# Attention and mixture-of-experts layer on one core: last batch's normalisation moved up, last output projection in halves

## What was changed

In the step of batch 7 (b = B-1) DVE picks and normalises the first half of batch 7 before it forms x2 of batch 6; ACT copies that half between the exponentials of the second half, and PE issues its weighted values ahead of the output projection of batch 6. The output projection of batch 7 goes half by half (g outside, t inside), into t_ps in place of n_ps, and stands in PE's order before the transposes of z of batch 6. z of batch 7 is transposed into bank_b in place of bank_a. DVE's `base_mult` and `back_logits` of batch 6 go behind `back_mv` and `back_z` of batch 7, and POOL's `base_add` of batch 6 behind `back_scale` of batch 7.

```diff
-        def o_bank(b):
-            return n_ps[:, 0] if b == B - 1 else bank_a
+        def z_bank(b):
+            return bank_b if b == B - 1 else bank_a
+
+        def o_rows(b):
+            return t_ps[:, 0:T, 0:D] if b == B - 1 else bank_a[:].rearrange("p (t d) -> p t d", t=T)
...
 # POOL, loop over steps
-                if exists(b - 2):
+                if exists(b - 2) and b < B:
                     base_add(b - 2)
...
                     back_scale(b - 1)
+                if b == B:
+                    base_add(b - 2)
...
 # ACT, exponential(b, g)
+                    if j == 2 and (b, g) == (B - 1, 1):
+                        copy_values(b, 0)
...
 # ACT, loop over steps
-                if exists(b):
+                if exists(b) and b < B - 1:
                     copy_values(b, 0)
...
 # DVE, loop over steps
                     normalise(b - 1, 1)
+                if b == B - 1:
+                    pick(b, 0)
+                    normalise(b, 0)
...
-                if exists(b):
+                if exists(b) and b < B - 1:
                     pick(b, 0)
...
-                if exists(b):
+                if exists(b) and b < B - 1:
                     normalise(b, 0)
                 if b == B - 1:
                     pick(b, 1)
                     normalise(b, 1)
-                if exists(b - 1):
+                if exists(b - 1) and b < B - 1:
                     base_mult(b - 1)
                     back_logits(b - 1)
             last = B - 1
             back_x2(last)
             back_stats(last)
             back_mv(last)
+            base_mult(last - 1)
             back_z(last)
+            back_logits(last - 1)
             back_logits(last)
...
 # PE
+            def last_o():
+                for g in range(G):
+                    pe.wait_ge(e_o, G * (B - 1) + g + 1)
+                    for t in range(T):
+                        ins = mm(o_rows(B - 1)[:, t], o_t[:, g, t * P:(t + 1) * P], wo_sb[:, g],
+                                 start=g == 0, stop=g == G - 1)
+                ins.then_inc(p_o, 1)
...
 # PE, back_z(b)
-                wait(pe, e_lg, b)
+                if b < B - 1:
+                    wait(pe, e_lg, b)
+                else:
+                    pe.wait_ge(s_pick, 2 * G * B)
...
 # PE, back_logits(b)
                 pe.wait_ge(e_zt, b + 1)
+                if b == B - 1:
+                    pe.wait_ge(e_lg, b)
...
 # PE, loop over steps
                     scores(b + 1, 0)
-                if exists(b - 1):
+                if b == B - 1:
+                    weighted_values(b, 0)
+                if exists(b - 1) and b < B:
                     back_o(b - 1)
                 if exists(b + 1):
                     scores(b + 1, 1)
-                if exists(b):
+                if exists(b) and b < B - 1:
                     weighted_values(b, 0)
                 if b == B - 1:
                     weighted_values(b, 1)
+                    last_o()
```

More of the change, by code:

```diff
@@ L656, in z_transposed @@
                 wait(act, p_lg, b)
-                nc.scalar.copy(z_t[:].rearrange("p k s -> p (k s)"), bank_a[:]).then_inc(e_zt, 1)
+                nc.scalar.copy(z_t[:].rearrange("p k s -> p (k s)"), z_bank(b)[:]).then_inc(e_zt, 1)
             def xn_transposed(b):
@@ L878, in back_x2 @@
                 wait(dve, e_z, b)
-                V.tensor_tensor(x2[:], o_bank(b)[:].rearrange("p (t d) -> p t d", t=T), x_bo[:, b % 2], ALU.add).then_inc(e_x2, 1)
+                V.tensor_tensor(x2[:], o_rows(b), x_bo[:, b % 2], ALU.add).then_inc(e_x2, 1)
             def back_stats(b):
@@ L1413, in weighted_values @@
                 ins.then_inc(p_pv, 1)
+            def last_o():
[5 more added lines that the diff above has]
+                ins.then_inc(p_o, 1)
             def back_o(b):
                 pe.wait_ge(e_o, G * (b + 1))
[L1418 to L1421, removed]
-                    wait(pe, e_lg, b)
+                pe.wait_ge(e_q, G * min(b + 3, B))
+                wait(pe, e_lg, b)
                 for t in range(T):
                     for g in range(G):
-                        ins = mm(o_bank(b)[:, t * D:(t + 1) * D], o_t[:, g, t * P:(t + 1) * P], wo_sb[:, g],
+                        ins = mm(o_rows(b)[:, t], o_t[:, g, t * P:(t + 1) * P], wo_sb[:, g],
                                  start=g == 0, stop=g == G - 1)
@@ L1437, in back_z @@
                     for t in range(T):
-                        ins = tr(bank_a[:, k * S + t * P:k * S + (t + 1) * P], z[:, t, k * P:(k + 1) * P], ident[:])
+                        ins = tr(z_bank(b)[:, k * S + t * P:k * S + (t + 1) * P], z[:, t, k * P:(k + 1) * P], ident[:])
                 ins.then_inc(p_zt, 1)
```

## The program it belongs to

```python
x = x + xattn(layernorm(x), ctx, ctx, mask)     # 8 batches, 256 tokens, 77 context rows, 16 heads
x = x + ffn(layernorm(x))

def xattn(query, key, value, mask, ...):
    q, k, v = heads(query @ wq + bq), heads(key @ wk + bk), heads(value @ wv + bv)
    scores = where(mask == 0, -1e9, einsum('bhqd,bhkd->bhqk', q, k) / sqrt(16))
    out = einsum('bhqk,bhkd->bhqd', softmax(scores), v)
    return merged(out) @ wo + bo

def ffn(z, ...):
    logits = z @ Wr + br                         # 2048 tokens, 8 experts, best 2, capacity 320
    ...                                          # each expert: its 320 highest-weighted tokens
    y = gelu(xe @ W1 + b1) @ W2 + b2             # 256 -> 1024 -> 256
    return layer_norm(scatter_add(y * gate) + z) * gamma + beta
```

## The kernel as it stood

| what | before |
|---|---|
| median of 3 runs (lowest to highest) | 298.08 us (294.96 to 300.98) |
| the profiled execution's own time | 299.34 us |
| its span | 297.5 us |
| busy: PE, DVE, ACT, POOL | 214.8, 198.1, 90.1, 98.7 us |
| chain that ended last: PE, DVE, issue, POOL | 41%, 38%, 7%, 6% of the span |

### Its profile

One profiled execution on the slowest core, in us unless ns is written; L12 is line 12 of the kernel. 1 busy time (PEld: TensorE's weight loads), 2 busy tenths in 40 slices (PEclk: granted clock), 3 DMA queues, 4 the chain that ended last, 5 costly groups with the idle time before them and its releaser, 6 DMA issues.

```text
span 297.5 us, 4776 instructions
## 1 busy us (share of the span) xinstructions
PE 214.8 (72%) x1472; PEld 140.1 (47%) x1472; DVE 198.1 (67%) x695; ACT 90.1 (30%) x186; POOL 98.7 (33%) x183
## 2 busy tenths in 40 slices
PE   1999879999799899899996875421121257999950
PEld 1746446466474665564654344320110135786830
DVE  5385486697697795966777949359899890036262
ACT  2115417254354373272523332010000004533200
POOL 3944010424631534235306114420000047124662
PEclk9999979999999999799999776555555555999995
DMA  7432100040320500400304004040005933201310
GB/s 217 128 109 69 47 2 1 4 162 2 114 85 2 195 5 0 142 2 31 113 2 141 1 0 144 5 136 1 0 0 159 366 113 100 79 35 53 108 44 29
DMA packets 19958, 21.92 MB, mean 74 GB/s; under 512 B 3902, under 2 KB 18492, under 8 KB 19932
## 3 DMA queue, kind: packets, MB, share of 16 engines
q1 hardware_dynamic: 17564, 17.15, 17.7%
q0 software_dynamic: 1136, 3.28, 3.7%
q10 hardware_dynamic: 1232, 1.18, 1.4%
HBM read 11.25 MB, written 10.35 MB: 73 GB/s over the span
## 4 chain that ended last, share of the span: by engine, by line
PE 41%; DVE 38%; issue 7%; POOL 6%; DMA 3%; ACT 2%; SPq 1%; DVEq 0%; POOLq 0%
PE bank_a L1263 17%; PE t_ps L1263 11%; PE n_ps L1263 8%; DVE recip_rows L865 6%; DVE junk L1105 5%; PE bank_b L1263 4%; DVE neg_max L832 4%; DVE k_quads L821 2%; POOL out L549 2%; DVE x L879 2%; DVE bn L884 2%; DVE recip_own L868 1%; DMA bias_rows<-in_L_xattn_wv_bias 1%; DVE q_t L809 1%; DVE o_t L872 1%
## 5 line engine op out<-in xcount | busy, mean ns | idle before, releaser
L629 ACT ACTIVATE probs<-t_ps 77x512 f32<-77x512 f32 x64 | 33.7, 593 | 34.3 <-PE t_ps L1263 34.3
L444 POOL TENSOR_TENSOR rs<-mv,eps 128x2 f32<-128x2 f32 x16 | 3.6, 224 | 101.4 <-DVE mv L891 61.1
L865 DVE RECIPROCAL recip_rows<-xe 128x256 f32<-128x256 f32 x16 | 27.9, 1744 | 0.0
L832 DVE TENSOR_REDUCE neg_max<-n_ps 128x8 f32<-128x616 f32 x30 | 23.8, 792 | 6.1 <-PE n_ps L1263 5.9
L1263 PE MATMUL n_ps<-k_quads,q_t 64*128 64x308 f32 x120 | 23.7, 471 | 0.5 <-DVE q_t L809 0.5
L526 POOL DMA_INDIRECT xe<-z_table,source_row x6 | 6.4, 1072 | 47.4 <-DVE target_row L1198 46.2
L1263 PE MATMUL t_ps<-xe_t,w_sb 128*128 128x320 f32 x64 | 19.8, 473 | 1.0 <-ACT xe_t L740 1.0
L1263 PE MATMUL t_ps<-addend_t,add_rows_of 125*77 125x256 bf16 x128 | 18.8, 295 | 1.9 <-ACT probs L629 1.5
L1263 PE MATMUL t_ps<-q_t,k_quads 32*77 32x256 f32 x256 | 19.9, 430 | 0.0
L1263 PE MATMUL n_ps<-counts,same_expert 128*128 128x3 bf16 x16 | 3.0, 187 | 22.5 <-DVE junk L1105 22.5
L1263 PE MATMUL n_ps<-w_sb,probs 128*128 128x256 f32 (+1 forms) x96 | 18.0, 382 | 0.0
(11 more groups left out here) (276 smaller groups left out, 467.8 us busy)
## 6 DMA issues: line engine op xcount, KB each, us to landing
w_sb<-in_L_ffn_W SPq DMA_DIRECT2D x4, 1024.0 KB, 9.4
x_in<-in_x SPq DMA_DIRECT2D x8, 256.0 KB, 2.9
z_table<-z SPq DMA_DIRECT2D x8, 256.0 KB, 2.3
state_table<-z SPq DMA_DIRECT2D x8, 256.0 KB, 2.7
state_table<-x_beta SPq DMA_DIRECT2D x8, 256.0 KB, 2.6
out<-base SPq DMA_DIRECT2D x8, 256.0 KB, 2.9
state_table<-state_rows SPq DMA_DIRECT2D x1, 640.0 KB, 3.2
mask_in<-in_mask_BxSxS_ik SPq DMA_DIRECT2D x8, 77.0 KB, 3.4
```

What stands on the lines that cost most here:

```text
L444: nc.gpsimd.tensor_tensor(rs[:], mv[:, :, 1], eps[:], ALU.add).then_inc(added, 1)
L629: nc.scalar.activation(probs[0:SK, g, j].rearrange("k s q -> k (s q)"), t_ps[0:SK, j], ACT.Exp).then_inc(e_exp, 1)
L832: V.tensor_reduce(neg_max[:, t, g], n_banks(b, k)[:, :, 0:J * SK].rearrange("p i (m k) -> p i m k", k=SK), AX.X, ALU.max, negate=True).the ...
L865: V.reciprocal(recip_rows[:], pv_sums[:, g, 1]).then_inc(s_recip, 1)
```

## Forecast, written ahead of the run

The prediction took an alternating DVE and PE chain, with nothing else in flight, to bound the tail. It summed 5.5 - 0.2 = 5.3 us, perhaps half a microsecond more from the clock, and forecast 292.5 us, range 289.5 to 295.8.

## Measured

The edit saved 1.4% of the run time.

The changed kernel takes 293.36 us (median of 5 runs, 291.86 to 298.29) against 297.27 us before (median of 5, 294.96 to 300.98). The ratio is 0.986, with a 95% interval of 0.9815 to 0.9905: 0.95 to 1.85% faster. The traced execution of the changed kernel was a disturbed one, at 298.29 us where the other four took 291.86 to 293.64, and such executions are left out of every ratio here.

The account below looks back on a forecast made before the run.

Parts of the forecast that it names:

- The reciprocal fills DVE's wait: In the tail, the pick and reciprocal of batch 7's first half fill DVE's wait for batch 6's projection, 2.91 us.
- o_t is whole 3.6 us sooner: At the end of batch 7's normalisation, o_t is complete at about 181.1 instead of 184.7 us.
- 177.9 + 0.8 + 1.75 + 0.9: On DVE: batch 6's x2 and statistics done at 177.9, then the second half's pick 0.8, reciprocal 1.75, shuffle and product 0.9 us.
- the 5.3 us that the prediction summed up: Total gain in the tail: 5.5 us from the earlier x2 of batch 7, less 0.2 us given back.
- Half of the last projection is left: On PE once o_t is whole: 1.9 instead of 3.8 us of projection remain, 1.9 us more gained.
- The weighted values go into PE's idle time: On PE, the weighted values of batch 7's first half run in idle time from 171 us; no separate gain stated.
- fits into the 1.2 us in which DVE waits for POOL: Before z of batch 7, the added multiplication of 0.9 us fits DVE's wait, leaving the chain as it was.
- Batch 6's transposes and logits behind the last projection give back 0 to 0.5 us: On PE, this work ends about when z of batch 7 is ready, costing 0 to 0.5 us.
- A higher clock may add half a microsecond: On PE, denser work may be granted a higher clock, gaining perhaps half a microsecond beyond the sum.

## Review

### Why the prediction was right in the total and off in its largest term

The prediction said 292.5 us, a gain of 1.9%, in a range of 289.5 to 295.8 us; measured were 293.36 us and, by the ratio, a gain of 1.4%. The mechanism was right. That the time came within 0.9 us is in part luck: the gain of 5.6 us was taken from a median of 298.08 us over three runs, which over five runs is 297.27 us, and the measured gain is 3.9 us. The range held gains from 2.3 to 8.6 us. The main cause of the gain is that two waits on one chain between DVE and PE were shortened at the end of the attention loop, where the ranking waits for the last logits. DVE's new order is worth 1.85 us and the halved last projection 1.70 us, each measured by undoing it alone in the changed kernel and reading how much later the residual sum of batch 7 (x2) starts. The granted clock was the same in these traces where it matters: 1.00 in the projection of batch 6, and 0.50 to 0.52 in the part of the last projection for which that sum waits. Together they are 3.55 us; the measured medians differ by 3.9 us.

**The reciprocal fills DVE's wait: right, but the step "o_t is whole 3.6 us sooner" was mis-sized.** o_t is what DVE normalises and PE then projects. Before, DVE stood idle while PE projected batch 6, and then normalised both halves of batch 7. The changed kernel normalises one of them in that idle time. What it saves is therefore the idle time, less what remains of it. In the trace that the prediction was read from, the idle times were 3.01 and 0.61 us, and 0.27 us remained after: 3.35 us of gain, and against that trace the last product of o_t starts 3.45 us sooner. (The prediction's own terms, 177.9 + 0.8 + 1.75 + 0.9, give 181.35 us for o_t, not 181.1; that is 3.4 us sooner.) In a second trace of the kernel before, the idle time was 2.27 us in one piece, which leaves 2.0 us, and 2.00 us is how much sooner that product starts. The difference goes with TensorE's granted clock. In the first trace it stood at 0.50 (1.2 GHz) in the second half of that projection and the weighted values behind it:

```profile
174.00:175.70 1.70, 1.70 (x9) 0.87 (x11) 0.00 (x0) 0.00 (x0) 0.00 (x0) 0.50 0.00 0
175.70:177.00 1.30, 1.30 (x17) 0.61 (x20) 1.22 (x3) 0.00 (x0) 0.00 (x0) 0.50 0.00 0
```

These are stretches of the kernel before: length, busy PE, weight loads, DVE, ACT, POOL, then the clock. The same eight matmuls took 2.91 us there, 2.18 us in the second trace, and 1.99 us in all six traces of the changed kernel and of kernels with part of the change undone; the weighted values behind them took 1.78 us in the first and 1.07 us in the second trace of before. Two of the kernels with part of the change undone do the same work in the same order as before up to this projection, and they too took 1.99 us, at a clock of 1.00; so the old order doesn't bring the low clock by itself. Some 1.5 us of the 5.3 us that the prediction summed up were no property of the kernel but of that one execution.

**Half of the last projection is left: right.** It said 1.9 instead of 3.8 us. The matmuls took 2.03 instead of 3.78 us, and with the projection put back whole x2 of batch 7 started 1.70 us later.

**The weighted values go into PE's idle time: right, but not what pays by itself.** They must come before DVE can normalise them. With them ahead and DVE's order as before, the tail (from the start of batch 7's max_rest to the start of the last logits) was 31.80 us, and with them behind too 31.81 us; in the changed kernel it was 29.50 us. They were not taken back alone with DVE's new order kept, so what that order would cost without them is open.

**The multiplication for batch 6's base, put before z of batch 7, "fits into the 1.2 us in which DVE waits for POOL": wrong by 0.3 us.** It does fit DVE's idle time, but it slows the engine that DVE is waiting for. From x2 to z it is 2.96 and 2.97 us in the two traces of before and 3.26 us in all six traces with the multiplication there. The timeline of the changed kernel's second trace:

```profile
187.06 0.85 DVE L919 SCALAR_TENSOR_TENSOR base<-z,rs,gamma_bc 128x256 f32<-128x256 f32 x2
187.31 0.25 POOL L447 TENSOR_TENSOR rs<-mv,eps 128x2 f32<-128x2 f32 x1 [2.95 <-DVE mv L898]
187.52 0.44 POOL L448 TENSOR_TENSOR neg_mean<-mv,minus_one 128x2 f32<-128x2 f32 x1
187.92 0.69 POOL L451 TENSOR_TENSOR rs<-rs,minus_half 128x2 f32<-128x2 f32 x1
188.64 0.74 DVE L908 TENSOR_SCALAR z<-x,mv,rs 128x256 f32<-128x256 f32 x2 [0.73 <-POOL rs L451]
```

and the same POOL work before, with DVE idle:

```profile
190.55 0.20 POOL L444 TENSOR_TENSOR rs<-mv,eps 128x2 f32<-128x2 f32 x1 [3.66 <-DVE mv L891]
190.70 0.20 POOL L445 TENSOR_TENSOR neg_mean<-mv,minus_one 128x2 f32<-128x2 f32 x1
190.85 0.70 POOL L448 TENSOR_TENSOR rs<-rs,minus_half 128x2 f32<-128x2 f32 x1
```

From the first POOL instruction to the third it is 0.61 us instead of 0.30 us: neg_mean took 0.44 instead of 0.20 us while DVE multiplied, and ended at 187.96 us where the multiplication ended at 187.91. The Trainium skill, "SBUF — State Buffer", section "SBUF: two separate sides", says that a DVE instruction with two inputs in SBUF and a GpSimd instruction that reads SBUF lock a shared port pair against each other for a whole instruction. The rows agree with that: the multiplication reads z and gamma_bc, and POOL's instruction is stretched while it runs. No run here took the multiplication away, so that this is the cause is inferred from the eight traces.

**Batch 6's transposes and logits behind the last projection give back 0 to 0.5 us: it was 0.** In the changed kernel's first trace these logits end at 190.49 us on PE, and z of batch 7 releases its own transposes at 192.08 us.

**A higher clock may add half a microsecond: it did, in those executions.** The last transposes took 0.63 us in both traces of the changed kernel, at a granted clock of 1.00, and 1.09 us in both of before, at 0.50; in the four kernels with part of the change undone they took 0.63 us once and 1.09 us three times, so it isn't sure to come with the change. With 0.3 us lost on POOL and 0.46 us won here, the tail against the second trace of before is 3.85 us shorter (33.35 to 29.50), and x2 starts 3.68 us sooner. The medians' 3.9 us, which the interval leaves uncertain by more than a microsecond, need nothing else.

### What to carry to other kernels

Before an idle time on the chain is booked as a gain, look at the granted clock of the matmuls that fill it, and take their duration from the other times the same matmuls run: one trace's 2.91 us was 2.18 us in a second trace of the same kernel and 1.99 us in the others. Fill a DVE wait with independent DVE work of about its length, and expect to gain that wait less what remains of it (2.27 less 0.27 us here, for about 3.3 us of moved work), as long as the work that is pushed back isn't waited for. Where DVE waits for POOL, work put into the wait can lengthen it, so check POOL's instructions beside it.

### What was not expected of the hardware

The loop's steps are alike, but one of them can take 4.8 us longer for the clock alone. The start of the maxima's split marks each step. In the changed kernel's first trace and in the first trace of before (timeline of DVE):

```profile
82.14 0.18 DVE L847 CAST addend<-neg_max 128x32 bf16<-128x32 f32 x1
106.89 0.18 DVE L847 CAST addend<-neg_max 128x32 bf16<-128x32 f32 x1
```

```profile
80.81 0.18 DVE L840 CAST addend<-neg_max 128x32 bf16<-128x32 f32 x1
100.76 0.18 DVE L840 CAST addend<-neg_max 128x32 bf16<-128x32 f32 x1
```

The step is 24.75 us in the one and 19.95 us in the other, 4.80 us more. Five groups of matmuls ahead of the low clock's end, from the router's product to the projection of q, took 11.04 us instead of 6.22 (the eight of the projection alone 3.78 instead of 1.99), 4.82 us more, which accounts for it. In the eight traces this step took 19.95 us twice, 21.55 to 21.57 us three times and 24.68 to 24.77 us three times. The stretches of the longer one:

```profile
80.00:85.00 5.00, 3.65 (x26) 2.89 (x25) 4.44 (x10) 1.39 (x3) 1.76 (x5) 0.85 0.94 286
85.00:90.00 5.00, 5.00 (x39) 2.24 (x37) 2.82 (x16) 1.56 (x3) 2.22 (x5) 0.50 0.03 10
90.00:95.00 5.00, 5.00 (x28) 3.87 (x28) 1.96 (x5) 2.05 (x4) 0.26 (x1) 0.62 0.00 0
```

PE was busy 3.65 of 5 us, then the clock fell to 0.50 and was at 0.50 and 0.62 in the ten microseconds after, in which PE was busy all the time. The Trainium skill, "TensorE: Matmul & The Clock Gate", section "What's actually happening", has the slow clock as the default that activity releases. Across the search behind the loop the rows agree: in the kernel before PE was busy 2.38 of 18.60 us there, at a clock of 0.50 (196.40:215.00). The stretch from 85 to 95 us does not fit it plainly, and there the measurement stands.

```profile
196.40:215.00 18.60, 2.38 (x12) 1.24 (x12) 16.58 (x100) 0.75 (x3) 0.00 (x0) 0.50 0.00 0
```

The second trace of the changed kernel had the same long step, 24.77 us, and that execution's time was 295.74 us. A step like that costs 4.8 us and the whole change gains 3.9, which is why spans could not be compared; runs of the kernel before alone lie up to 6 us apart (294.96 to 300.98 us).
